# A hybrid convolution, attention and expert block: second queries issued by SyncE, half a bias moved on GpSimd, narrow copies on ScalarE

### What is the reference?

```python
def _L1_attn_ref(x, W_qkv, W_proj, b_proj):       # tokens of width 192, 6 heads of 32
    qkv = jnp.einsum('btc,fc->btf', x, W_qkv).reshape(Bq, Tq, H, 3, HS)
    k, q, v = qkv[..., 0, :], qkv[..., 1, :], qkv[..., 2, :]
    wei = jnp.einsum('bqhd,bkhd->bhqk', q, k) * HS ** (-0.5)
    wei = jax.nn.softmax(jnp.where(causal[None, None], wei, -jnp.inf), axis=-1)
    out = jnp.einsum('bhqk,bkhd->bqhd', wei, v).reshape(Bq, Tq, H * HS)
    out = jnp.einsum('btf,cf->btc', out, W_proj) + b_proj
    return jnp.einsum('btf,cf->btc', out, W_proj) + b_proj

x = _L0_conv_ref(x, ...)                           # channel attention with depthwise convolutions
t = _to_tokens(x)                                  # 16 images of 1024 tokens of width 192
t = t + _L1_attn_ref(_ln_t(t), ...)
t = t + _L1_ffn_ref(_ln_t(t), ...)                 # 4 experts, the best 2 of each token
return _from_tokens(t, x)
```

### What does the change do?

SyncE issues the second wave of query loads, between its second and third waves of keys; GpSimd issued them before. GpSimd adds the first half of the bias ahead of chunk 0's `inverse_wide` and the second half behind it, and VectorE waits for the halves one at a time. The pieces of heads 1 and 4 in chunks 0 to 3, which VectorE copied, are copied by ScalarE; the waits for the stacks follow from that.

```diff
--- before.py
+++ after.py
@@ -420,7 +420,7 @@
                 taken = {"act": 0, "dve": 0}
                 for n, (qc, h) in enumerate(SOFT):
                     for k0 in range(0, qc + 1, TPC):
-                        eng = "dve" if k0 or (not wide_unit(n) and h % 3 == 1) else "act"
+                        eng = "dve" if k0 else "act"
                         taken[eng] += 1
                         self.of[n].append(len(self.pieces))
                         self.pieces.append((eng, taken[eng], k0, min(TPC, qc + 1 - k0)))
@@ -545,6 +545,9 @@
                 for j in range(2):
                     for r, part in enumerate((QKh, QKh, QKl)):
                         load_keys(sp, 1, j, r, part)
+                for j in range(2):
+                    for r, part in enumerate((QKh, QKl, QKh)):
+                        load_queries(sp, 1, j, r, part)
                 sp.wait_ge(qk_lo, NQ * (i + 1))
                 for j in range(2):
                     for r, part in enumerate((QKh, QKh, QKl)):
@@ -802,13 +805,11 @@
                     load_queries(g, 0, j, 1, QKl)
                 if i:
                     send(i - 1, 6, NC)
-                for j in range(2):
-                    for r, part in enumerate((QKh, QKl, QKh)):
-                        load_queries(g, 1, j, r, part)
-                for j in range(2):
-                    output_bias(i, j)
+                output_bias(i, 0)
                 for qc in range(NC):
                     inverse_wide(i, qc)
+                    if qc == 0:
+                        output_bias(i, 1)
                     if qc == 2 and i + 1 < B:
                         image_rstd(pool, i + 1)
                     if qc == TPC:
@@ -1058,8 +1059,8 @@
                         dve.wait_ge(pT_ps, blocks_before(i, t))
                         if qc:
                             dve.wait_ge(pv_ps, 2 * (NC * i + qc - 1) + (1 if h < 4 else 2))
-                        if n in (1, 2 * H + 1, H * TPC):
-                            stacks_loaded(dve, i, (1, 2 * H + 1, H * TPC).index(n))
+                        if n == H * TPC:
+                            stacks_loaded(dve, i, 2)
                         v.tensor_copy(PT[h][:, k0:k0 + nb, :],
                                       bank(pass_bank(t))[:, 0:P * nb].rearrange("p (k q) -> p k q", q=P)
                                       ).then_inc(PT_dve, 1)
@@ -1084,8 +1085,8 @@
                                     ALU.mult).then_inc(at_sb, 1)
 
             def attended(i, k):
-                if k == 0:
-                    dve.wait_ge(tb_sb, 2 * (i + 1))
+                if k % TPC == 0:
+                    dve.wait_ge(tb_sb, 2 * i + k // TPC + 1)
                 dve.wait_ge(o_ps, NC * i + k + 1)
                 v.tensor_tensor(t_sb[:, k, :], acc_of(k)[:, 0:CE], t_sb[:, k, :], ALU.add).then_inc(o_sb, 1)
```

### What does the profiler show before the change?

The page is one execution under the profiler, slowest core; times in us unless marked ns, Lnnn a source line. Parts: engine busy times, 40 slices in busy tenths (PEclk is TensorE's granted clock), DMA queues, the critical chain, the costliest instruction groups (busy, mean ns, idle before and its releaser), DMA issues. The chain is left out here.

```text
span 3470.6 us, 72444 instructions
## 1 busy us (share of the span) xinstructions
PE 3123.4 (90%) x26642; PEld 2379.4 (69%) x26642; DVE 2251.7 (65%) x5747; ACT 1835.8 (53%) x3868; POOL 929.2 (27%) x1238
## 2 busy tenths in 40 slices
PE   4998898998988989889898898984999999999995
PEld 1666666666665666656666566663888888888885
DVE  3866677667776677767777677763455555555653
ACT  1546455464563645636446365472555555555553
POOL 2131313313133131230322303252032332323223
PEclk9999999999999999999999999997999999999997
DMA  7545445453454534544446444443576776767663
GB/s 188 135 122 143 110 121 132 127 134 110 124 136 126 134 105 125 154 124 121 114 115 162 126 108 123 109 119 114 172 223 203 220 214 205 219 209 218 216 205 126
DMA packets 250372, 519.82 MB, mean 150 GB/s; under 512 B 70919, under 2 KB 152775, under 8 KB 240377
## 3 DMA queue, kind: packets, MB, share of 16 engines
q1 hardware_dynamic: 212126, 444.13, 45.8%
q0 software_dynamic: 33792, 69.25, 6.9%
q10 hardware_dynamic: 4107, 1.81, 0.3%
HBM read 242.82 MB, written 117.71 MB: 104 GB/s over the span
## 5 line engine op out<-in xcount | busy, mean ns | idle before, releaser
L1050 DVE TENSOR_REDUCE minus_max<-ps 128x1 f32<-128x128 f32 (+7 forms) x768 | 570.3, 749 | 319.2 <-PE ps L1771 315.5
L1468 ACT ACTIVATE p_sb<-ps,minus_max 128x128 f32<-128x128 f32 (+7 forms) x768 | 567.2, 741 | 56.2 <-DVE minus_max L1050 52.5
L1781 PE MATMUL ps<-ident,p_sb 128*128 128x128 f32 x3456 | 551.0, 286 | 40.4 <-ACT p_sb L1468 15.9
L1355 DVE TENSOR_TENSOR g_lo<-g,g_hi 128x512 fp32r<-128x512 f32 x402 | 282.8, 704 | 369.9 <-ACT g_hi L1592 369.9
L1591 ACT ACTIVATE g<-ps,bcur 128x512 f32<-128x512 f32 x402 | 276.6, 688 | 429.4 <-PE ps L1966 429.4
L1781 PEld LDWEIGHTS ps<-ident,p_sb 128*128 128x128 f32 x3456 | 382.6, 146 | 91.3 <-issue 34.6
L1482 ACT ACTIVATE PT<-ps 128x512 f32<-128x512 f32 (+3 forms) x640 | 340.6, 532 | 190.1 <-PE ps L1781 182.1
L1769 PE MATMUL ps<-KS,QS 96*128 96x512 f32 (+3 forms) x1152 | 413.2, 418 | 30.6 <-ACT p_sb L1468 29.4
L1982 PE MATMUL ps<-w_all,g_hi 128*128 x1608 | 434.5, 351 | 0.0
L1646 PE MATMUL ps<-ring,wconv 125*32 125x512 f32 (+1 forms) x3072 | 358.1, 606 | 15.6 <-DMA ring<-padded_scratch 15.6
L845 POOL DMA_INDIRECT got<-expert_rows,slot x256 | 260.0, 1016 | 335.0 <-issue 271.0
(11 more groups left out here) (276 smaller groups left out, 5540.9 us busy)
## 6 DMA issues: line engine op xcount, KB each, us to landing
ring<-padded_scratch SPq DMA_DIRECT2D x576, 204.0 KB
cur<-w_all SPq DMA_DIRECT2D x67, 1536.0 KB, 7.1
routed_rows<-zero_rows SPq DMA_DIRECT2D x67, 384.0 KB, 4.9
xgt<-routed_rows SPq DMA_DIRECT2D x67, 384.0 KB, 4.2
expert_rows<-y_rows SPq DMA_DIRECT2D x67, 384.0 KB, 3.0
padded_scratch<-xpad SPq DMA_DIRECT2D x32, 435.0 KB, 3.5
x_sb<-x SPq DMA_DIRECT2D x16, 768.0 KB, 5.5
KS<-QKh SPq DMA_DIRECT2D x128, 96.0 KB, 2.3
```

What stands on the lines that cost most here:

```text
L1050: v.tensor_reduce(nmx[:, qc, h:h + 1], score_place(n), AX, ALU.max, negate=True).then_inc(mx_sb, 1)
L1355: v.tensor_tensor(g_lo[:, n % 2, :], g32[:, n % 2, :], g_hi[:, n % 2, :].bitcast(F32), ALU.subtract).then_inc(lo_sb, 1)
L1468: a.activation(p_sb[n % NP][:, 0:P * (qc + 1)], score_place(n), ACT.Exp, bias=nmx[:, qc, h:h + 1], accum_out=ls[:, qc, h:h + 1]).then_inc( ...
L1781: last = t.transpose(bank(pass_bank(piece))[:, P * k:P * (k + 1)], p_sb[n % NP][:, P * (k0 + k):P * (k0 + k + 1)], ident[:, :])
```

### What were the times without the change?

| | before |
|---|---|
| time, median of 3 runs | 3472.13 us (3471.01 to 3472.13) |
| profiled execution | 3472.44 us, its span 3470.6 us |
| busy: TensorE matmul | 3123.4 us (90%) |
| busy: VectorE, ScalarE, GpSimd | 2251.7 us, 1835.8 us, 929.2 us |
| granted TensorE clock, mean | 0.961 |
| bias on GpSimd, L783 | 32 times, 1837 to 1870 ns, first at 120.2 us, last at 2269.4 us |
| issue of a query load on GpSimd, L357, in one image | 12 times, median 545 ns |
| those query loads, issue to landing, in one image | 3.7 to 5.5 us |

### What happened to the run time?

Change in run time: -4.0%.

The changed kernel takes 3333.33 us (median of 4 runs, 3329.86 to 3340.08) against 3472.13 us: a ratio of 0.9595, 95% interval 0.9578 to 0.9612, or 139 us less. The prediction was 3388 us, with a range down to 3345. One disturbed run (4002.45 us) of the kernel in which the queries alone were moved is left out of what follows.

The account below looks back on a forecast made before the run. The prediction took the matrix engine (TensorE) as the image loop's pacer, standing still once an image for GpSimd. It summed 66 + 40 - 16 - 6 = 84 us gained, giving 3388 us, range 3345 to 3425.

Parts of the forecast that it names:

- The wait: Image loop, TensorE waiting for GpSimd's spreading of chunk 0's inverse sums: 5.1 us an image, 0.7 left, 66 us gained.
- The clock: Stretch behind the wait, 9 us at clock 0.50: runs faster without idling, 2.7 us an image, 40 us gained.
- The copies: Eight narrow copies an image go to ScalarE, busy before the wait: about 1 us an image, 16 us lost.
- The queries on SyncE: SyncE issues six more loads; chunk 2's scores may wait for the second queries: 0.4 us an image, 6 us lost.

### Why was the prediction right in direction and too small?

The main cause, as predicted, is that TensorE no longer waits for GpSimd once an image. What GpSimd did ahead of spreading chunk 0's inverse sums was issuing six query loads (4.4 us from the last send to the bias) and adding a bias (3.6 us). With the query loads alone moved to SyncE the kernel took 3355.2 us, 118.5 us less than before, out of the change's 139 us.

- **The wait: 66 us forecast, 77 us measured.** The forecast read 5.1 us an image from the waits and left 0.7 us of it standing. Nothing of the 5.15 us stayed: the transposes follow the inverse sums by 0.8 us in every image, as in the first image of the kernel before, which never had the wait.
- **The clock: 40 us forecast, 41 us measured.** The granted clock was 0.50, the 1.2 GHz level, for 9 us behind the wait. With 4.25 us of filler matmuls in the wait and nothing else changed, the clock over the image loop went from a mean of 0.96 to 1.00 and the kernel took 3432.83 us instead of 3473.72 us. There the clock still fell in two of 15 images. Where it stayed up, it was worth 2.8 us an image, and 3.05 us with the query loads moved, so the estimate for 15 images is 42 to 46 us; the forecast had 2.7 us an image. The Trainium skill, page "TensorE: Matmul & The Clock Gate", section "HAM oscillation — how this bites in real kernels", describes the same thing in a loop that waits for data: the array is throttled in each wait, and each burst behind one starts cold. The traces here agree: the clock fell at the wait in all 15 images, and at that place in none of them in the changed kernel, without the wait.
- **The copies: 16 us of loss forecast, 21.6 us of gain measured.** This is the step that failed, by 38 us, the largest error: the forecast had the copies as a cost on ScalarE, and they were a gain on VectorE. With everything but the copies the kernel took 3354.95 us, with them 3333.33 us. The forecast said that ScalarE, busy 5.15 of 6 us ahead of the wait, would be made the slower engine. But that stretch holds only chunk 0 and the start of chunk 1, with the narrowest copies. Six of the eight copies, and the widest, lie in chunks 1 to 3, where VectorE also works on the next image's statistics and its scaling. In chunk 3 it was busy 8.93 of 10 us and ScalarE 7.51, in the kernel before; the row below (busy us of TensorE, its weight loads, VectorE, ScalarE, GpSimd) could have been read ahead of the change. The copies on ScalarE took 0.34, 0.45 and 0.60 us an image off chunks 1, 2 and 3. When VectorE was given 3.8 us an image of work that nobody waits for, 15.7 of the 21.6 us were lost again; by stretches it was 0.27 us an image in chunk 1 and 0.52 us in chunk 3, but only 0.08 us in chunk 2. So in chunks 1 and 3 it is mostly VectorE's time that counts, not who copies; what the gain in chunk 2 comes from is not shown.

```profile
1290.00:1300.00 10.00, 8.60 (x106) 6.44 (x98) 8.93 (x17) 7.51 (x18) 0.71 (x3) 1.00 0.01 2
```

- **The queries on SyncE: 6 us of loss forecast, none measured.** The stretch of chunk 1, in which chunk 2's first scores are made, takes 6.95 us with the queries alone moved, and the same 6.95 us where they stay on GpSimd and fillers keep the clock up (in 12 of images 1 to 14; the mean of 7.25 us has the two in which the clock fell). It is not longer, and the later stacks are not late either: from chunk 3 to the next image an image takes 103.98 us instead of 104.37 us. The Trainium skill, page "DMA: Bandwidth & Descriptors", section "Issuing engines are not separate DMA queues", says that loads from any engine share the same 16 DMA engines and that another issuer saves only the time of issuing. That fits: the DMA engines' busy time in an image is about the same (0.51 of 133.85 us after, 0.48 of 143.14 us before), and the loads did not come late. What was gained is GpSimd's issuing time of 4.4 us an image, which was on TensorE's path, and with it the clock.

Put together: 77 us for the wait, 41 us for the clock, and 21.6 us for the copies give 139.6 us; 139 us were measured. That this closes to a microsecond is luck in part, as the 41 us include two images in which the clock still fell, and the kernels also differ by a few us outside images 1 to 14. Against that sum the forecast of 84 us had 11 us too little for the wait, 6 us for a wait that did not come, and 38 us from the wrong sign of the copies. The wait and the clock had been forecast with the right mechanism, the copies with the wrong one.

The bias moved alone took 3442.00 us, 31.7 us less. Once the queries are gone from GpSimd it adds nothing that these runs can tell: 3354.95 us with it, 3355.2 us without. With both halves of the bias ahead, GpSimd there still waits 0.39 us for the inverse sums in the traced image, and in one image of 15 the transposes come 0.5 us late.

### What carries over to other kernels?

An off-path engine that executes in program order can hold the busiest one up for the length of everything queued ahead of the one small result it owes; look there before making anything faster. Count a wait of TensorE at its length plus what the clock costs behind it (here 5.15 us and about another 3 us an image), and test the second part by filling the wait with matmuls. When work moves between two engines, read both engines' busy time in each stretch where the work lies, the widest pieces above all, and not in the one stretch that happens to be in view.

### What did the runs show of the hardware?

A wait of 4.52 us was followed by 9 us at half clock although TensorE was busy for 8.93 us of them. Shorter waits did not spare the clock: with half the bias moved and 2.84 to 4.63 us of waiting left, it fell in all 15 images, and in the one with 4.40 us its mean over the next 8 us was 0.81.

Half clock did not double the time. The stretch behind the wait took 9.26 us in the mean against 6.95 us at full clock. TensorE was busy in it for 5.84 of 6.95 us at full clock and for all of 9.79 us at a mean clock of 0.52, so a part of its longer matmuls went into time in which it had been idle. Over images 1 to 14, 150 us at half clock cost about 3 us an image, some 42 us in all. The lines are that stretch in one image before the change and in one with fillers in the wait: its length, the busy us of TensorE, its weight loads, VectorE, ScalarE and GpSimd, then clock, DMA share and GB/s.

```profile
1272.07:1281.86 9.79, 9.79 (x56) 6.52 (x56) 6.22 (x17) 5.01 (x17) 0.53 (x2) 0.52 0.88 245
1254.21:1261.16 6.95, 5.84 (x56) 3.92 (x56) 5.60 (x15) 4.86 (x17) 0.53 (x2) 1.00 0.99 309
```
